# Head vectors spread from two partition rows, in a graph network kernel on one core

### What is the reference?

```python
x = _layernorm(x + _L0_gnn_ref(x, adj, W, a_src, a_dst))        # attention, one head
x = _layernorm(x + _L1_gnn_ref(x, adj, W, a))                   # attention, 128 features, beside its projection
x = _layernorm(x + _L2_gnn_ref(x, adj, W, b))                   # graph convolution, bias times degree
x = _layernorm(x + _L3_gnn_ref(x, adj, W_heads, a_heads, W_out, a_out, w1, b1, w2, b2, ln_gamma, ln_beta))
# in the attention layers, for every head:
Wh = x @ W
f1 = Wh @ a[:O];  f2 = Wh @ a[O:]                                # a score for each node
attn = softmax(where(adj > 0, leaky(f1[:, None] + f2[None, :]), -inf))
out = attn @ Wh
```

### What was edited?

The four head vectors arrive as two rows of 1024 numbers, on partitions 0 and 64, in two transfers. The first spread of the joint row is followed by those of heads 0 and 2, then come five spare matmuls and the first projection; the second spread of the joint row stands beside those of heads 1 and 3, one step later. Heads count on two semaphores of their own. Heads 2 and 3 are no longer spread in the next turn, where fifteen spare matmuls stand in place of five. The vectors of the second layer and its degree bias are worked on by VectorE two turns later than before. `u.at(5, c_elu, 1)` replaces three lines that now stand side by side and gives the same order.

```diff
--- before.py
+++ after.py
@@ -30,7 +30,7 @@
 WH_COLUMNS = W1_COLUMNS + 2 * H * DC
 WO_COLUMNS = WH_COLUMNS + 2 * HC
 VECTORS = 4
-ROW, ROWS = 1536, 7
+ROW, ROWS = 1536, 3
 L1_READ, HEAD_READ, OUT_READ = W1_COLUMNS, W1_COLUMNS + 2 * DC, WO_COLUMNS
 ADJ_DEG, ADJ_MADE = 6, 7
 
@@ -270,7 +270,8 @@
         wo_s = flat(h_s).rearrange("p (c f) -> p c f", c=HC)
         w2_s = flat(p3).rearrange("p (k c f) -> p k c f", k=2, c=DC)
         ff_s = flat(p3_t).rearrange("p (k c f) -> p k c f", k=2, c=DC)
-        ah_row = flat(proj3)[0:1, 0:2 * H * D]
+        HEAD_ROWS = (0, 64)
+        ah_rows = [flat(proj3)[k:k + 1, 0:H * D] for k in HEAD_ROWS]
         vector_row = flat(proj3)[32:33, 0:ROW]
         junk = elu4[:, :].rearrange("p (k f) -> p k f", k=2)
         a0_bc = bank_b0[:, :].rearrange("p (k f) -> p k f", k=2)
@@ -285,6 +286,7 @@
         adj_in, adj_t_in = sem("adj_in"), sem("adj_t_in")
         vectors_in, ah_in = sem("vectors_in"), sem("ah_in")
         spread = sem("spread")
+        head_spread = [sem(f"head_spread{k}") for k in range(2)]
         vec_in = sem("vec_in")
         w0_in, w1_in, w2_in = sem("w0_in"), sem("w1_in"), sem("w2_in")
         wh_in, wo_in, ff_in = sem("wh_in"), sem("wo_in"), sem("ff_in")
@@ -717,20 +719,26 @@
                 for _ in range(count):
                     nc.tensor.matmul(dst[:, 0:P], ident[:, :], ident[:, :], start=True, stop=True)
 
-            def spread_row(dst, k, row, arrived):
-                pe.wait_ge(arrived, 16)
-                nc.tensor.matmul(dst, ones[k:k + 1, :], row, start=True, stop=True).then_inc(spread, 1)
+            def spread_row(dst, k, row):
+                return nc.tensor.matmul(dst, ones[k:k + 1, :], row, start=True, stop=True)
 
             def spread_head(s, h):
                 if s.again:
                     return
-                spread_row(head_banks[h][:, :], 0, ah_row[:, h * 2 * D:(h + 1) * 2 * D], ah_in)
+                pe.wait_ge(ah_in, 32)
+                spread_row(head_banks[h][:, :], HEAD_ROWS[h // 2], ah_rows[h // 2][:, h % 2 * 2 * D:(h % 2 + 1) * 2 * D])\
+                    .then_inc(head_spread[h // 2], 1)
+
+            def spread_second(s):
+                if s.again:
+                    return
+                spread_row(bank_b1[:, :], 32, vector_row[:, 512:1024]).then_inc(spread, 1)
 
             def spread_out(s):
                 if s.again:
                     return
                 pe.wait_ge(attended, WH_COLUMNS)
-                spread_row(bank_d0[:, :], 32, vector_row[:, 1024:1536], vectors_in)
+                spread_row(bank_d0[:, :], 32, vector_row[:, 1024:1536]).then_inc(spread, 1)
 
             def a_project(s):
                 if not s.again:
@@ -1004,9 +1012,7 @@
                 u.late(6, d_mix)
                 u.early(6, d_turn)
                 u.main(6, d_turn)
-                u.at(3, spread_head, 2)
-                u.at(3, spread_head, 3)
-                u.unit(0, 3, spare, 5, bank_b1, L1_READ)
+                u.unit(0, 3, spare, 15, bank_b0, W0_COLUMNS)
                 u.at(3, b_transpose)
                 u.at(5, c_turn, 0)
                 u.main(6, d_mix)
@@ -1024,7 +1030,9 @@
                 u.at(5, c_mix, 1)
                 u.main(3, b_scores)
                 u.main(2, a_project)
-                u.unit(0, 2, spare, 1, bank_a1)
+                u.at(2, spread_head, 0)
+                u.at(2, spread_head, 2)
+                u.unit(0, 2, spare, 5, bank_a1)
                 u.early(2, a_project)
                 u.unit(31, 6, spare, 11, bank_b0)
                 u.late(6, d_ff1)
@@ -1043,8 +1051,9 @@
                 u.main(5, c_mix, 3)
                 u.early(4, c_transpose)
                 u.early(2, a_scores)
-                u.at(2, spread_head, 0)
+                u.at(2, spread_second)
                 u.at(2, spread_head, 1)
+                u.at(2, spread_head, 3)
                 u.late(5, c_mix, 3)
                 u.late(4, c_transpose)
                 u.early(5, c_mix, 3)
@@ -1078,8 +1087,8 @@
                 u.main(5, d_project_low, 0)
                 u.late(5, d_project, 1)
                 u.late(4, c_project, 3)
-                u.unit(0, 2, spare, 4, bank_b1, L1_READ)
-                u.unit(1, 2, spare, 7, bank_c0, HEAD_READ)
+                u.unit(1, 2, spare, 8, bank_c0, HEAD_READ)
+                u.unit(0, 2, spare, 4, bank_a0)
                 u.early(2, a_turn)
                 u.main(2, a_turn)
                 u.early(4, c_project, 2)
@@ -1129,8 +1138,8 @@
 
             pe.wait_ge(made, 6)
             spare(None, FIRST_SPARE, bank_a1)
-            spread_row(bank_b0[:, :], 32, vector_row[:, 0:512], vectors_in)
-            spread_row(bank_b1[:, :], 32, vector_row[:, 512:1024], vectors_in)
+            pe.wait_ge(vectors_in, 16)
+            spread_row(bank_b0[:, :], 32, vector_row[:, 0:512]).then_inc(spread, 1)
             run_turns(turn)
 
 
@@ -1219,6 +1228,8 @@
                         act.wait_ge(mixed3, s.before * H)
                     else:
                         act.wait_ge(spread, ROWS)
+                        for heads in head_spread:
+                            act.wait_ge(heads, 2)
                 b, third = FILL_ORDER[k]
                 nc.scalar.copy(proj3[:, b, third * FILL:(third + 1) * FILL],
                                (bank_c1 if k else bank_c0)[:, 0:FILL]).then_inc(head_proj_kept, 1)
@@ -1478,7 +1489,9 @@
                 u.at(2, high_l2)
 
             act.dma_start(vector_row, vectors.rearrange("(a n) -> a n", a=1)).then_inc(vectors_in, 16)
-            act.dma_start(ah_row, ah.rearrange("h f -> (h f)").rearrange("(a n) -> a n", a=1)).then_inc(ah_in, 16)
+            for k, row in enumerate(ah_rows):
+                act.dma_start(row, ah[2 * k:2 * k + 2, :].rearrange("h f -> (h f)").rearrange("(a n) -> a n", a=1))\
+                    .then_inc(ah_in, 16)
             act.dma_start(adj_i[:, :], adj[:, :]).then_inc(adj_in, 16)
             act.dma_start(adj_ti[:, :], adj_t[:, :]).then_inc(adj_t_in, 16)
             run_turns(turn)
@@ -1718,7 +1731,7 @@
 
                 if s.again:
                     return
-                dve.wait_ge(spread, 3 + h)
+                dve.wait_ge(head_spread[h // 2], h % 2 + 1)
                 dve.wait_ge(wh_in, 16 * H)
                 for c in range(DC):
                     for k in range(2):
@@ -1749,10 +1762,7 @@
                 u.main(3, neg_max, att1)
                 u.main(3, b_second_half)
                 u.early(3, b_second_half)
-                u.early(5, c_elu, 1)
-                u.late(5, c_elu, 1)
-                u.at(0, attend_l1)
-                u.main(5, c_elu, 1)
+                u.at(5, c_elu, 1)
                 u.main(2, top, att0)
                 u.late(2, top, att0)
                 u.late(3, invert, att1)
@@ -1799,6 +1809,8 @@
                 u.late(4, c_neg_max, 0)
                 u.early(4, c_top, 0)
                 u.early(2, invert, att0)
+                u.at(2, attend_l1)
+                u.at(2, degree_bias)
                 u.main(4, c_top, 0)
                 u.early(3, b_norm1)
                 u.main(4, c_neg, 0)
@@ -1856,7 +1868,6 @@
                 u.early(3, b_conv_low, 0)
                 u.main(4, c_invert, 0)
                 u.early(2, a_norm)
-                u.at(0, degree_bias)
                 u.main(4, c_neg_max, 1)
                 u.main(3, b_conv_low, 1)
                 u.main(6, moments, norm4)
```

### What does the profiler show before the change?

How to read it: one execution, slowest core, us unless ns; L and a number is a source line. 1 busy time by engine, 2 the same in 40 slices (tenths; PEclk the granted TensorE clock), 3 DMA queues, 4 the chain that set the end, 5 groups by cost and what they waited for, 6 DMA issues and landing times.

```text
span 1047.7 us, 24613 instructions
## 1 busy us (share of the span) xinstructions
PE 1024.0 (98%) x8100; PEld 1003.3 (96%) x8100; DVE 762.1 (73%) x3193; ACT 839.4 (80%) x2540; POOL 747.5 (71%) x1011
## 2 busy tenths in 40 slices
PE   8899999999999999999999999999999999999995
PEld 5699999999999999999999999999999999999994
DVE  3886877777777777777777777777777777777543
ACT  3488888888888888888888888888888888888763
POOL 3666777777777777777777777777777777777762
PEclk9999999999999999999999999999999999999998
DMA  4200010011111001111100110110011101000000
GB/s 147 81 22 22 21 32 26 7 32 32 31 32 32 23 10 32 32 32 32 32 20 13 32 32 31 32 32 14 19 32 32 31 32 32 12 20 12 1 12 31
DMA packets 39555, 30.83 MB, mean 29 GB/s; under 512 B 2434, under 2 KB 39426, under 8 KB 39427
## 3 DMA queue, kind: packets, MB, share of 16 engines
q1 hardware_dynamic: 39136, 29.11, 9.2%
q10 hardware_dynamic: 292, 0.15, 0.1%
HBM read 20.86 MB, written 8.39 MB: 28 GB/s over the span
## 4 chain that ended last, share of the span: by engine, by line
PE 94%; DVE 3%; ACT 1%; POOL 1%; issue 1%; ACTq 0%; POOLq 0%; DVEq 0%
PE bank_c L692 28%; PE bank_d L692 24%; PE bank_a L692 20%; PE bank_b L692 7%; PE bank_c L881 3%; PE bank_c L894 3%; PE bank_b L685 1%; PE bank_a L983 1%; PE bank_d L685 1%; PE bank_d L708 1%; PE bank_d L703 1%; PE bank_b L703 1%; PE bank_b L708 1%; PE bank_b L718 1%; PE bank_a L703 1%
## 5 line engine op out<-in xcount | busy, mean ns | idle before, releaser
L496 POOL TENSOR_TENSOR h_l<-h_s,h_h 128x512 fp32r<-128x512 f32 x128 | 162.5, 1291 | 4.1 <-ACT h_h L1255 4.0
L692 PE MATMUL bank_c<-p_t,proj 128*128 128x128 f32 x1024 | 132.5, 277 | 1.5 <-ACT p_t L1243 0.8
L1651 DVE SCALAR_TENSOR_TENSOR h_s<-elu,bank_c 128x512 f32<-128x512 f32 x128 | 87.8, 686 | 59.4 <-POOL elu L517 59.1
L517 POOL TENSOR_SCALAR elu<-elu 128x512 f32<-128x512 f32 x128 | 79.3, 620 | 65.3 <-ACT elu L1248 65.2
L692 PEld LDWEIGHTS bank_c<-p_t,proj 128*128 128x128 f32 x1024 | 122.1, 191 | 2.6 <-ACT p_t L1243 1.3
L435 POOL TENSOR_TENSOR norm_rstd<-norm_var_eps,half_c 128x2 f32<-128x2 f32 x160 | 110.1, 696 | 4.2
L692 PE MATMUL bank_d<-wo_h,h_h 128*128 128x258 f32 x512 | 105.3, 287 | 0.0
L692 PE MATMUL bank_d<-wo_l,h_h 128*128 128x258 f32 x512 | 103.2, 283 | 0.0
L1237 ACT ACTIVATE p<-z,neg_max 128x128 f32<-128x128 f32 x256 | 100.4, 410 | 0.0
L1536 DVE TENSOR_SCALAR x<-bank_a,norm_moments,norm_rstd 128x256 f32<-128x256 f32 x128 | 63.7, 539 | 48.6 <-POOL norm_rstd L435 48.3
L1223 ACT COPY proj<-bank_c 128x344 f32<-128x344 f32 x192 | 85.9, 448 | 16.3 <-PE bank_c L692 14.1
(11 more groups left out here) (193 smaller groups left out, 3340.4 us busy)
## 6 DMA issues: line engine op xcount, KB each, us to landing
xt_s<-x_t_in_dram SPq DMA_DIRECT2D x64, 128.0 KB, 3.3
x<-x_in_dram SPq DMA_DIRECT2D x32, 256.0 KB, 2.9
out_dram<-result SPq DMA_DIRECT2D x32, 256.0 KB, 3.2
wh_stage<-wh_in_dram SPq DMA_DIRECT2D x4, 256.0 KB, 5.7
h_s<-wo_in_dram SPq DMA_DIRECT2D x1, 1024.0 KB, 8.1
p<-w_t_in_dram SPq DMA_DIRECT2D x1, 512.0 KB, 5.9
p_t<-ff_in_dram SPq DMA_DIRECT2D x2, 256.0 KB, 4.4
w_s<-w_in_dram SPq DMA_DIRECT2D x1, 256.0 KB, 2.9
```

What stands on the lines that cost most here:

```text
L496: pool.tensor_tensor(h_l[:, h, :, :, :], h_s[:, h, :, :, :], h_h[:, h, :, :, :].bitcast(F32), ALU.subtract).then_inc(h_lo, 1)
L517: pool.tensor_scalar(elu3[:, h % 2, :], elu3[:, h % 2, :], 1.0, -1.0, ALU.mult, ALU.add)\
L692: last = nc.tensor.matmul(dst, left, right, start=(opens and not adds and k == 0), stop=(closes and k == len(pairs) - 1))
L1651: nc.vector.scalar_tensor_tensor(h_s[:, h, :, :, :].rearrange("p c b n -> p (c b n)"), elu3[:, h % 2, :], 0.0, (bank_c0, bank_c1)[h % 2][: ...
```

### How fast was the old version?

| | |
|---|---|
| time, median of 3 | 1047.13 us (1047.04 to 1047.32) |
| profiled execution | 1049.45 us, span 1047.7 us |
| mean granted TensorE clock | 0.993 of full |
| TensorE busy | 1024.0 us, 98% |
| VectorE, ScalarE, GpSimd busy | 762.1, 839.4, 747.5 us |
| chain that ended last | TensorE 94%, VectorE 3%, others 1% or less |

### What did the forecast say?

The prediction took TensorE, almost without a gap from about 60 us, to bound the kernel, so only savings at the start move the end: 1.9 + 1.6 = 3.5 us, giving 1043.6 us, range 1041.0 to 1046.8.

### Faster or slower?

The edit hardly moved the run time (-0.39%).

| | before | after |
|---|---|---|
| time, median of 11 | 1047.32 us (1047.01 to 1050.12) | 1045.00 us (1043.57 to 1045.97) |
| profiled execution, its span | 1049.45 us, 1047.7 us | 1045.97 us, 1044.1 us |
| second scores of the heads (start) | 58.59 us | 54.93 us |
| from there to the end of the span | 989.1 us | 989.2 us |

The kernel became faster: ratio 0.9961, 95% interval 0.9950 to 0.9971. The two medians differ by 2.3 us, which alone would be a ratio of 0.9978, and the profiled executions by 3.5. Both kernels scatter from execution to execution by 2.4 to 3.1 us, as much as that gain; fastest against fastest the gain is 3.4 us (1047.01 to 1043.57), slowest against slowest 4.2 (1050.12 to 1045.97).

What follows compares the result with a forecast made beforehand.

Steps and rivals of the forecast that it cites:

- the chain of VectorE: After the start: it follows the saved stretch and was to carry the whole 3.5 us to the end.
- The first term: Ahead of the turn of the weights: the second group of three rows takes 1.89 instead of 3.78 us, 1.9 us earlier.
- if the clock stays high: Between 25 and 30 us: fifteen spare matmuls replace two one-row spreads, so the transposition takes 0.60 instead of 1.12 us.
- the forecast's strongest way to the other side: Clock still low when the fifteen spare matmuls start: they take 7.8 us, transposition 2 us later, kernel 1049.5 us; slower 0.09.
- The second term: Transposition and products behind it, between 25 and 30 us: shorter at a high clock, 1.6 us in all.
- the sum: Whole start of the kernel: 1.9 + 1.6 = 3.5 us saved, carried to the end.

### Why was the prediction right, and where its steps were off?

The forecast was 1043.6 us in a range of 1041.0 to 1046.8, faster by over 0.2%. The kernel took 1045.0 us instead of 1047.3 by the medians, with a ratio of 0.9961 (0.9950 to 0.9971).

**Where it acts.** The forecast said that a saving at the start moves the end unchanged. That held to 0.1 us in the profiled executions. From the second transposition of the head scores (58.59 us before, 54.93 after; "second head scores" below) to the end there were 989.1 us in the kernel before, 989.2 in the changed one, and the same in six variants. The forecast had the chain of VectorE carry the saving. By the chain that ended last this is so from about 34 to 58 us in both kernels; from there on it is mostly TensorE's.

**The main cause: spreads on different partition groups run side by side.** Before, six spreads ran in six steps near the start, four of them at 1.2 GHz by their length, 3.71 us for two; now they run in two steps of three. In the second of these the three matmuls start within 0.01 us and take no longer than one alone. With all rows on one partition group and everything else as changed, the kernel took 1050.6 us, a ratio of 1.0021 (1.0012 to 1.0030) to the kernel before: 5.6 us more than the changed kernel (6.3 by the ratios), and slower than before the change. So the move of the head spreads, the added spare matmuls and the later work of VectorE, without the overlap, lose time.

**The first term, 1.9 us for the turn of the weights.** It stood in the right place and was too small: the turn came at 15.15 us instead of 17.93, 2.8 us earlier. At the low clock the term is nearly what was forecast: in the changed kernel with four of the five spare matmuls ahead of the first projection replaced by a one-row spread, the profiled execution was at the low clock until about 20 us, and the turn came at 16.24 us, 1.7 us earlier than before. In the profiled execution of the changed kernel the clock also rose near 11 us, so the three spreads took 1.1 us and the four spare matmuls behind them 1.16 instead of 2.08. (The forecast calls these eight; the row's x8 counts every fp32 matmul twice, which changes no sum.) Then TensorE waited 0.5 us for the exponentials, and nothing more was to be had there. The first projection did not start where it had but 0.46 us later (8.80 against 8.34 us), as the spreads of heads 0 and 2 began 0.45 us behind the first.

**The step that failed: "if the clock stays high".** It did not stay high. It fell as before and for as long, only earlier: 0.50 from about 14.7 to 21.5 us instead of 23.3 to 30.1. The fifteen spare matmuls began at 1.2 GHz, as the forecast's strongest way to the other side had it, but the clock rose among them: they took 5.1 us, not 7.8. Of the 2.8 us 1.1 were given back up to the transposition: the mixing ahead of them ran wholly at the low clock (2.07 us instead of 1.55), and VectorE was ready at 22.6 us while they ended at 23.3. The second term came nevertheless. The transposition took 0.60 instead of 1.12 us, the products of the second layer 1.13 instead of 1.94, and by the scores of the second layer (26.08 against 29.44 us) the lead had grown from 1.7 to 3.4 us. The forecast had 1.6 us for this, the traces show 1.6 between these two points and 0.3 more up to the next scores of the first layer (28.42 against 32.09 us), and 3.7 in all at the second head scores against the 3.5 forecast. That the sum came so near is in part luck: the early rise of the clock, which the forecast did not have, gave about 1 us at the turn of the weights, and the low stretch, which it took not to come, took 1.1 us back.

**What the fifteen spare matmuls are worth.** Less than the forecast let one think. With five of them the kernel took 1045.06 us, a ratio of 0.9970 (0.9957 to 0.9983), not to be told from the changed kernel. When the low stretch did lie over the transposition, as in the profiled execution with five, 4.6 us passed from the transposition to the scores of the second layer (22.29 to 26.89 us) against 3.0 in the changed kernel, and the span was 1.4 us longer (1045.5 against 1044.1). Three of ten executions with five took 1047.4 to 1047.5 us, above all eleven of the changed kernel; whether the fifteen prevent these is open. Four one-row spreads in their place gave 1047.19 us, but they held TensorE for 7.2 us and so put off the transposition to 24.88 us (22.29 with five), which is most of their cost in the profiled executions.

**Why the medians show 2.3 us and the traces 3.6.** The ratio, 0.9961, is 4.1 us, while the medians alone give 0.9978. Both kernels scatter: the changed one had spans of 1041.8, about 1043.2 and about 1044 us with mean granted clocks of 0.996 to 0.997, 0.995 and 0.994. Its profiled execution is the slowest of its eleven and that of the kernel before (1049.45 us) one of its slower too. Fastest against fastest the gain is 3.4 us (1047.01 to 1043.57), slowest against slowest 4.2 (1050.12 to 1045.97), so the 3.6 us of the traces lies nearer to the gain than the 2.3 of the medians. That the clock's rises and falls at the start cause this scatter fits the profiled executions; the others leave no rows, so for those it is argued only.

**What stays open.** The kernel before with its heads on two groups and nothing else changed reached a span of 1044.2 us in one execution, as good as the changed kernel's profiled one, and gained nothing clear in the comparison (0.9993, 0.9981 to 1.0005). So the overlap is needed for the gain, but overlap in pairs was not enough for a clear one. Running its four head spreads together, which empties the third turn, did not lift it clearly (0.9982, median 1047.8), and replacing most of the spare matmuls ahead of the first projection of the changed kernel did not bring it down clearly (0.9964, median 1046.1). Between the last two the likely cause is the number of steps in which the six spreads run, four against two: in their profiled executions, at nearly equal clock up to 35 us, it makes 1.7 us at the turn of the weights and 1.4 us at the transposition. The span differs by 2.1 us, but 0.7 of that comes from a second fall of the clock near 38 us in the slower one, and the fastest executions of the two are alike (1045.1 us). These two kernels also differ in when VectorE works on the vectors of the second layer, which was never tried by itself. How much of the rest is the clock at a given phase of the start was not separated.

### What carries over to other kernels?

Small matmuls with few rows should lie on different partition groups and be issued next to each other; the count that likely matters is that of steps, so fill every step with as many groups as there are rows to spread (three here). Check first that the matmuls stand on the path: here it was TensorE ending at 18.1 us while the exponentials were ready at 14.9. At the start of a kernel, where the clock goes up and down, compare many executions: one profile put a change that gained nothing clear level with one that gained 0.2 to 0.4%.

### What did the runs show of the hardware?

**The granted clock reads 1.00 before it was granted.** In every trace the rows of the first microseconds say 1.00, while the matmuls take the time of the low clock: 0.25 us for one of 128 columns at 1.75 us, 0.14 us near 45 us, and 1.06 against 0.59 us for half a spread. The variant with a one-row spread in place of early spare matmuls showed 1.00 from the start to 45 us although its matmuls were slow until about 20 us. In the first stretch the lengths of equal matmuls tell the clock, the column does not. It also makes the mean misleading: executions of the kernel before at a mean of 0.997 had spans of 1049.0 to 1049.1 us, those at 0.992 had 1045.4 to 1045.9.

**The clock stayed low through one-row matmuls, in one execution.** With four one-row spreads, 7.2 us of them, ahead of the first transposition TensorE had no gap from 17.8 to 28.9 us, and the clock stayed at 1.2 GHz until 28.8. With fifteen spare matmuls on 128 rows in the same place it rose at about 21.5. That is one execution of each kernel. The one with one-row spreads is the second slowest of ten, and two of the ten took 1044.6 us, so in others the clock may have risen earlier.

**The clock can fall a second time.** In three variants (all rows on one group, one-row spreads ahead of the transposition, the four heads together on two groups) the profiled execution was at 0.50 again for about 3 us, beginning between 37.5 and 40.4 us, and the same work of TensorE there took 6.1 to 6.2 us instead of 5.4. Each time TensorE had just run the third spread of the joint row, which stands alone, and waited 0.4 to 0.6 us for ScalarE; the other five profiled executions have the same spread and wait and no fall.

**The phase of the clock at the start differs between executions.** By the Trainium skill, "TensorE: Matmul & The Clock Gate", section "What's actually happening", the low clock is the default, activity lifts it, and the observation runs freely and does not start with the kernel, so that the same kernel has a different number of slow matmuls each time. The traces agree that the number differs: the kernel before and the one with nothing but its heads moved to two groups have the same instructions of TensorE up to 12 us, and the first scores at 11.73 us took 0.69 us in the profiled execution of the former and 0.43 us in that of the latter.

**Matmuls of one spread group need not start together.** In the profiled execution of the changed kernel those of heads 0 and 2 started 0.45 us behind the first (4.64 against 4.19 us), in the profiled executions of three variants with the same transfers they started within 0.01 us of it (4.19 to 4.20). The transfers of the two head rows are the likely cause; it was not tested.
